# Between two graph layers: group 2 turned and projected ahead of any sums, masks moved, biases added sooner, first stackings per pair of heads

### What does this kernel compute?

```python
# layer 0: clipped attention, a softmax per chunk of 256 keys, the chunks summed
q, k, v = (x @ W.T + b for each)                      # (H, N, 64)
scores = clip(q @ k.T / 8, -10, 10); scores = where(adj == 0, -10, scores)
attn = softmax(scores over each chunk of 256 keys)
out = (sum over chunks of attn @ v) @ Wo.T + bo + x
x = layernorm(x + (layernorm(out) * gamma + beta))
# layer 1: graph attention
Wh = x @ W; e = leaky_relu(a_src . Wh_i + a_dst . Wh_j, 0.2)
alpha = softmax(where(adj != 0, e, -inf)); h = elu(alpha @ Wh)
x = layernorm(x + h)
```

### What does the change do?

The first group's q and k parts are stacked and awaited per pair of heads rather than per head, and V's first piece is no longer split around the first scores. On TensorE group 2 is turned and projected ahead of all sums. GpSimd adds the biases of groups 2 and 3 earlier (group 3's ahead of the provisional powers) and makes the low parts of piece 0 and the products of piece 1 between the two roots. VectorE's masks move behind both residuals, and fewer stand ahead of group 3's output. ScalarE applies group 2's last norm first and makes steps 8 to 11 behind group 3's copies.

```diff
 stackings of the first group (queues of SyncE and ScalarE)
-            def stack_first(p):
-                sp.wait_ge(s_qkl, QK.index(("Q", 0, p)) + 1)
-                q_parts(0, p, 0)
-                sp.wait_ge(s_hi, 2 * p + 2)
-                k_part(sp, 0, p, 0, 0)
-                q_parts(0, p, 1)
-                k_part(sp, 0, p, 1, 0)
             for p in range(FT):
-                stack_first(p)
+                stack_q(0, p)
+                stack_k(0, p)
                 for e in range(2):
                     for k in range(2):
-                        k_part(sp, tg, p, e, k)
+                        if tg or e == 0:
+                            k_part(sp, tg, p, e, k)
             def stack_first_k(p):
-                for e in range(2):
-                    k_part(act, 0, p, e, 1)
+                for k in range(2):
+                    k_part(act, 0, p, 1, k)
 TensorE, layer 0
             def scores0(k):
-                if k < H:
-                    pe.wait_ge(s_first[h], 4 * DMA)
-                elif c == 0:
-                    pe.wait_ge(s_qst[h // 2], 4 * DMA * g)
-                elif g == 0 and c % 2 == 0:
-                    pe.wait_ge(s_kst[h // 2], 4 * DMA * (c // 2))
+                if c == 0:
+                    pe.wait_ge(s_qst[h // 2], 4 * DMA * (g + 1))
+                if g == 0 and c % 2 == 0:
+                    pe.wait_ge(s_kst[h // 2], 4 * DMA * (c // 2 + 1))
-            side(("V", 0, 0), 0, 2)
+            side(("V", 0, 0))
             for k in range(UNITS):
                 scores0(k)
-                if k == 0:
-                    side(("V", 0, 0), 1, 2)
-                elif k in PIECE_AT:
+                if k in PIECE_AT and k:
 GpSimd
-                if g == 1 and u in (2, 6):
-                    add_biases(0, u // 4)
+                if g >= 1 and u in (2, 6):
+                    add_biases(g - 1, u // 4)
-                if u in (30, 31) and 1 <= g < NG - 1:
-                    add_biases(g, u - 30)
+            for i in range(2):
+                add_biases(NG - 1, i)
             pool.wait_ge(s_xy0, 2)
             ...
             products(0)
             for i in range(2):
-                add_biases(NG - 1, i)
-            products_low(0)
-            for i in range(2):
                 add_beta(NG - 1, i)
             pool.wait_ge(s_x1, NG - 1)
             roots(GT, s_lnf)
+            products_low(0)
+            products(1)
             roots(GT, s_ln2)
             ones_of_wh(NG - 2)
             pool.wait_ge(s_x1, NG)
-            whole(1)
+            products_low(1)
             ones_of_wh(NG - 1)
 TensorE, between the layers
-            sums(0, 1)
             for f in range(FT):
                 side(("T2", NG - 2, f))
-            sums(1, 2)
             side(("AB", NG - 2, 0))
             for i in range(2):
                 side(("Wh", NG - 2, i))
-            sums(2, 3)
             side(("AT", NG - 2, 0))
-            sums(3, 4)
+            sums(0, 3)
             for f in range(FT):
                 side(("T2", NG - 1, f))
-            sums(4, 5)
+            sums(3, 4)
             side(("AB", NG - 1, 0))
             ...
             side(("Wh", NG - 1, 1))
-            sums(5, 8)
+            sums(4, 8)
 ScalarE, between the layers
+            post(NG - 2, PER_G)
             act.wait_ge(s_tt, TURNS.index(("T1", NG - 1, 1)))
             side(("T1", NG - 1, 1))
+            step(0)
             w_high(0)
-            step(0)
-            step(1)
-            post(NG - 2, PER_G)
             act.wait_ge(s_x1, NG - 1)
-            step(2)
-            step(3)
             for f in range(FT):
                 side(("T2", NG - 2, f))
-            step(4)
-            step(5)
+            for m in range(1, 6):
+                step(m)
             for i in range(2):
                 side(("Wh", NG - 2, i))
             side(("AT", NG - 2, 0))
             step(6)
             step(7)
-            step(8)
-            step(9)
             for f in range(FT):
                 side(("T2", NG - 1, f))
-            step(10)
             w_high(1)
-            step(11)
+            for m in range(8, 12):
+                step(m)
 VectorE, between the layers
             def post_last():
                 for i in range(2):
                     resid(("Wo", g, i))
                     dve.wait_ge(s_rs, 2 * g + i + 1)
                     statistics(z, (2 * i, 2 * i + 1), 2 * i)
-                    if i == 0:
-                        masks(0, 2)
                 dve.wait_ge(s_x1, g)
                 variances(GT)
+                masks(0, 2)
                 ...
-                masks(2, 3)
+                copy_ab(("AB", NG - 2, 0))
                 settled()
                 ...
-                copy_ab(("AB", NG - 2, 0))
                 settled()
                 statistics(z, range(GT))
                 variances(GT)
-                masks(3, 6)
+                masks(2, 4)
                 dve.wait_ge(s_ln2, NG)
             ...
             post_last()
-            masks(6, 9)
+            masks(4, 8)
             ...
-            masks(9, 10)
+            masks(8, 9)
             ...
-            masks(10, 11)
+            masks(9, 11)
```

More of the change, by code:

```diff
@@ L342, in build @@
         s_kst = [sem(f"k_stacked{p}") for p in range(FT)]
-        s_first = [sem(f"first_parts_stacked{h}") for h in range(H)]
         s_qst = [sem(f"q_stacked{p}") for p in range(FT)]
@@ L446, in k_part @@
             src = parts_of(("K", tg, p))[D * e:D * e + D, 1, k, :].rearrange("p (c n) -> p c n", c=2)
-            engine.dma_start(k16[D * k:D * k + D, 2 * tg:2 * tg + 2, 2 * p + e, :],
-                             src).then_inc(s_kst[p] if tg else s_first[2 * p + e], DMA)
+            engine.dma_start(k16[D * k:D * k + D, 2 * tg:2 * tg + 2, 2 * p + e, :], src).then_inc(s_kst[p], DMA)
         @block.sync
@@ L498, in stack_q @@
                 for e in range(2):
-                    q_parts(g, p, e)
+                    for k in range(2):
+                        sp.dma_start(q16[D * k:D * k + D, g % 2, :, 2 * p + e, :],
+                                     parts_of(("Q", g, p))[D * e:D * e + D, 0, :, :]).then_inc(s_qst[p], DMA)
             def store_a(g):
@@ L1051, in high @@
                         before = -1
-                    if before == 0:
-                        for e in range(2):
-                            act.wait_ge(s_first[e], 4 * DMA)
-                    elif before >= 2:
-                        act.wait_ge((s_qst, s_kst)[s][before % 2], 4 * DMA * (before // 2))
+                    if before >= 0:
+                        act.wait_ge((s_qst, s_kst)[s][before % 2], 4 * DMA * (before // 2 + 1))
                     nc.scalar.activation(parts_of(job)[:, s, 0, :], o, ACT.Identity,
```

### What does the profiler show before the change?

How to read it: one execution, slowest core, us unless ns; L and a number is a source line. 1 busy time by engine, 2 the same in 40 slices (tenths; PEclk the granted TensorE clock), 3 DMA queues, 4 the chain that set the end, 5 groups by cost and what they waited for, 6 DMA issues and landing times.

```text
span 574.5 us, 21552 instructions; the slowest of 8 cores (570.4 to 574.5 us)
## 1 busy us (share of the span) xinstructions
PE 504.5 (88%) x9166; PEld 418.7 (73%) x9166; DVE 480.9 (84%) x899; ACT 467.3 (81%) x931; POOL 291.0 (51%) x199
## 2 busy tenths in 40 slices
PE   3899999889877799879899978698999989999982
PEld 2677777567555468657667656597999989999981
DVE  1678988889899888899889898594989788999975
ACT  1488888798888797889997979757998989898693
POOL 0266556588998968998968896541000000000101
PEclk9999999999999899999999998898999999999997
DMA  7631424531323222123231131110021332100013
GB/s 201 177 118 52 134 75 121 120 105 51 102 74 103 84 76 66 49 76 110 77 105 46 40 41 36 38 39 2 5 58 41 78 92 40 39 22 22 5 39 110
DMA packets 32367, 41.13 MB, mean 72 GB/s; under 512 B 2768, under 2 KB 20880, under 8 KB 32272
## 3 DMA queue, kind: packets, MB, share of 16 engines
q1 hardware_dynamic: 30720, 38.97, 25.1%
q10 hardware_dynamic: 1552, 0.79, 0.5%
HBM read 29.23 MB, written 4.23 MB: 58 GB/s over the span
## 4 chain that ended last, share of the span: by engine, by line
PE 49%; DVE 19%; ACT 17%; issue 9%; DMA 3%; POOL 2%; SPq 1%; DVEq 0%; POOLq 0%; ACTq 0%
PE ps L987 12%; PE ps L937 10%; PE ps L918 8%; PE ps L992 7%; DVE room L1482 7%; ACT room L1091 5%; ACT room L1183 4%; PE ps L848 4%; PE ps L805 4%; ACT ps L1131 3%; DVE room L1536 3%; DVE edge L1298 2%; PE ps L809 2%; DMA room<-room 2%; DVE room L1507 2%
## 5 line engine op out<-in xcount | busy, mean ns | idle before, releaser
L622 POOL TENSOR_TENSOR room<-room 128x1024 f16<-128x1024 f32 x111 | 215.2, 1946 | 84.6 <-ACT room L1091 84.5
L937 PEld LDWEIGHTS ps<-room 128*128 128x128 bf16 (+1 forms) x4096 | 140.2, 99 | 61.3 <-issue 38.9
L1091 ACT ACTIVATE room<-room,consts 128x1024 f32<-128x1024 f32 x128 | 149.4, 1167 | 42.7 <-DVE room L1482 41.6
L987 PE MATMUL ps<-room 128*128 128x130 bf16 (+3 forms) x2048 | 167.4, 213 | 11.4 <-DVE room L1536 11.1
L937 PE MATMUL ps<-room 128*128 128x65 bf16 (+1 forms) x4096 | 146.9, 195 | 31.9 <-DVE room L1507 27.7
L1482 DVE SCALAR_TENSOR_TENSOR room<-ps,clip_hi 128x1024 f32<-128x1024 f32 x128 | 155.1, 1212 | 17.3 <-PE ps L918 15.6
L1183 ACT ACTIVATE room<-adj_in,ab 128x1024 bf16<-128x1024 f32 (+1 forms) x144 | 141.3, 1047 | 15.2 <-DVE room L1536 12.8
L987 PEld LDWEIGHTS ps<-room 128*128 128x128 bf16 x2048 | 130.2, 98 | 13.7 <-issue 7.0
L992 PE MATMUL ps<-room,edge 128*128 128x65 bf16 x1504 | 134.2, 194 | 0.0
L918 PE MATMUL ps<-room 128*128 128x512 f16 x512 | 133.2, 383 | 1.0 <-DMA room<-room 1.0
L992 PEld LDWEIGHTS ps<-room,edge 128*128 128x128 bf16 x1504 | 116.0, 97 | 0.0
(11 more groups left out here) (120 smaller groups left out, 479.0 us busy)
## 6 DMA issues: line engine op xcount, KB each, us to landing
adj_in<-adjT SPq DMA_DIRECT2D x32, 512.0 KB, 4.1
room<-room SPq DMA_DIRECT2D x32, 128.0 KB, 2.5
adj_in<-a_scratch SPq DMA_DIRECT2D x16, 256.0 KB, 4.3
xt_wh<-xT SPq DMA_DIRECT2D x4, 512.0 KB, 7.0
xk<-x SPq DMA_DIRECT2D x4, 512.0 KB, 5.5
x_scratch<-xk SPq DMA_DIRECT2D x4, 512.0 KB, 3.3
xt_wh<-x_scratch SPq DMA_DIRECT2D x4, 512.0 KB, 3.8
room<-room SPq DMA_DIRECT2D x28, 64.0 KB, 2.4
```

Of the source, the lines that this page charges most:

```text
L622: nc.gpsimd.tensor_tensor(probs_lo[:, k % LOWS, :, :], probs[:, k % PROBS, :, :], probs_hi[:, k % PROBS, :, :], ALU.subtract).then_inc(s_l ...
L937: last = nc.tensor.matmul(ps[:, context_bank(k), t * DV:t * DV + width], p[:, slot, j, t * P:t * P + P], v[:, c, h, j, :], start=(j == 0 a ...
L987: last = nc.tensor.matmul(o[:, 0:DX if both else DV], g_bufs[:, m % 4, tok], w[:, h, jt, 0:DX if both else DV], start=first, stop=False, s ...
L1091: nc.scalar.activation(probs[:, k % PROBS, :, :], probs[:, k % PROBS, :, :], ACT.Exp, scale=0.125, bias=consts[:, 0:1]).then_inc(s_e0, 1)
```

### What were the times without the change?

| | before |
|---|---|
| time, median of 3 runs | 577.21 us |
| profiled execution | 576.34 us |
| its span (slowest core) | 574.5 us |
| PE, DVE, ACT, POOL busy | 88%, 84%, 81%, 51% |
| PE idle before sums, for masks (L987 on L1536) | 11.1 us in all |
| chain that ended last: PE, DVE, ACT, issue | 49%, 19%, 17%, 9% |

### What happened to the run time?

The edit saved 0.65% of the run time.

The changed kernel took 573.57 us (median of 10 runs, 572.96 at the lowest), the kernel before 577.39 us in as many: ratio 0.9935, 95% interval 0.992 to 0.995, so 3.8 us faster. (In some executions the cores of a die ran at a lower granted clock and took longer; they are left out of every ratio, and where nearly every execution had such a die, the mean span of the cores with a granted clock above 0.97 is given in place of a ratio, for the kernel before as well.)

The account below looks back on a forecast made before the run. It took group 3's chain at the layer seam as the bound, TensorE being full afterwards: 6.1 us sooner, minus 1.3 for one more sum and 1.5 for GpSimd, net 3.3 us; forecast 574.0 us, range 570.6 to 577.2.

Parts of the forecast that it names:

- Node scores 6.1 us sooner: Between the layers: group 3's node scores start at about 383.4 us instead of 389.51, 6.1 us sooner.
- 1.5 us for meetings with GpSimd: Between the layers: GpSimd's products and piece 1 low parts fall beside VectorE's masks and slow things, estimated cost 1.5 us.
- The same 11.3 us from the second residual to the output: VectorE's chain at the seam: from second residual to group 3's output still 11.3 us, so output at 380 us.
- forecast 4.7: VectorE at the seam: second residual directly follows the first, at about 368.6 us instead of 373.28, 4.7 us sooner.
- the strongest way to a slower kernel: TensorE starves at about 376 to 380, clock falls, GpSimd stretches VectorE, start adds 1 us: 579 us; slower chance 0.09.
- Turning and copies behind step 7 instead of 9: ScalarE at the seam: group 3's copies wait behind fewer steps; output at 380 us, node scores at about 383.4.
- One sum more left behind them, 1.3 us: TensorE after group 3's node scores: one more sum of 32 matmuls remains to be done, costing 1.3 us.
- The start, counted as 0: Kernel start: later first scores offset by both heads coming without half of V between; net gain 0 us.
- forecast 0.4: Kernel start: first scores wait for eight transfers of a pair, perhaps 0.4 us later.

### Why was the prediction right in its time, and which steps were wrong?

The forecast was 574.0 us, faster; measured were 573.57 us against 577.39. The sum was right, most of its terms were not, and they cancelled: that the total came within 0.5 us is in good part luck.

- **Main cause of the outcome.** Between the layers the kernel before had ScalarE make four steps of layer 1 (one instruction for each tile of neighbours), 4.26 us in one block, from about when group 3's output was ready up to the copies of its turned form, on which node scores, projection and maximum hang. TensorE was idle for 1.8 us meanwhile, and on the page's core it worked off what followed at a granted clock of 0.71. From the start of the turning to the copies it took 3.1 us before and 0.7 us after the change, which is 2.5 us won. Moving just two of these steps behind the copies in the kernel before gave 573.33 us, ratio 0.9932, as much as the whole change (0.9935); the sums of layer 1 went on 4.4 us sooner. In the change the same queue is emptied twice: group 2, turned and projected first, lets ScalarE make steps 6 and 7 by the time the output is ready, and steps 8 and 9 stand behind. With these two put back into the changed kernel the sums went on only 0.3 us later, and the kernel stayed 2.9 us faster than before by the mean span of the cores with a granted clock above 0.97. Either way is enough; they do not add up. (That it is group 2's early projection which frees steps 6 and 7 is read from the traces, where the second of them ends 1.9 us behind the output before and 0.1 us after; it was not tried by itself.)
- **"Node scores 6.1 us sooner", less 1.5 us for meetings with GpSimd: wrong.** They came 1.3 us sooner (27.1 to 25.8 us from the copy of group 3's first turned half, mean of eight cores).
- **"The same 11.3 us from the second residual to the output": this step failed.** The second residual did come 3.9 us sooner (forecast 4.7), the output only 0.5 us. (The forecast counted five masks in this stretch before and four after; both kernels have four.) The 1.5 us set down for GpSimd beside the masks was 3.5 us, and beside other instructions: the masks ran at their full rate (1.29 us for two), and the four multiplications by gamma took 5.17 us in place of 1.67. With GpSimd's low parts and products out of their way they took 1.66 us, and the kernel 571.83 us, 0.9902 of before. The Trainium skill, "SBUF — State Buffer", section "Who interferes with whom", says that a VectorE instruction with two SBUF inputs contends with a GpSimd instruction that reads SBUF. This case agrees: these multiplications read two tensors from SBUF. The one that began ahead of GpSimd's low parts took 0.48 us, as all four did before, the next 2.38 us beside low parts of 2.15 us, and the last two 1.27 us beside products of 1.23 us.
- **A wait that was not foreseen.** VectorE copies group 2's node scores behind those multiplications, and TensorE needs their bank for the second half of group 2's projection: it waited 3.28 us on the page's core (2.76 us on the mean of eight), and ran that projection at a clock of 0.50, to which it had fallen 1.2 us before this wait. The prediction had named starvation, a falling clock and a stretched VectorE as the strongest way to a slower kernel. All three came, though TensorE starved for the copied node scores and not for a mask, and cost part of the gain, not all of it: with GpSimd's order put back the wait was 1.07 us on the page's core (0.85 us on the mean), and the kernel 1.7 us faster.
- **"Turning and copies behind step 7 instead of 9", 1.5 us from the output to the node scores: half of it.** They follow the end of the output by 4.2 us in place of 5.0. The copies came 2.5 us sooner behind the start of the turning, but TensorE, late and with its sums ahead of the turning, began the turning 1.9 us behind the output in place of 0.8, and its own node scores came a little later behind the copies (1.6 us in place of 1.1).
- **Left out of the sum: what follows the node scores.** From their start to the next sum it took 8.2 us before and 5.9 us after. 2.3 us more were won there, on the page's core with a clock of 1.00 in place of 0.71, and no term stood for it. Seven of eight cores fell to the lower clock there before, behind the 1.8 us of idle time, and none after the change or with just two steps moved.
- **One sum more left behind them, 1.3 us: right.** Sum 5 (counted from 0), the first that stands at the same place in both, shows it: sums go on 3.6 us sooner, and sum 5, with one more ahead of it, comes 2.2 us sooner. At sum 18 it is 3.1 us, 0.9 us of it because layer 0 ended sooner, which leaves the same 2.2 us.
- **The start, counted as 0: wrong.** It gained about 1 us. Counted from the first projection the first scores come 0.9 us later, as they wait for eight transfers (forecast 0.4), but from the scores on VectorE's fifth clip of scores comes 1.9 us sooner. With this part of the change alone the kernel took 576.03 us, ratio 0.9976. Most of it is a meeting that no longer happens: before, GpSimd began its first low part 0.4 us ahead of VectorE's making of the second chunk's edges, which then took 2.07 us; after, the edges began 0.2 us ahead of it and took 0.68 us. One wait on GpSimd in the kernel before, and nothing else, brought them to 0.68 us and the fifth clip 1.2 us nearer to the first scores. The other 0.7 us is the stacking by pairs or the undivided V; these two were not parted.

### What carries over to other kernels?

Where a result travels through an in-order engine, look at what that engine has queued between the moment when the result is ready and its use, and take that away first: two steps moved on ScalarE were worth as much (573.3 us) as a rearrangement of five engines (573.6 us). Drawing a chain ahead brings nothing if the work put in its old place stretches it: after each move, list what GpSimd reads from SBUF while VectorE is on the path. And do not add up two gains that empty the same queue.

### What was not expected of the hardware?

- Which of the two engines starts first decides: an edge instruction on VectorE (128x1024, int32 in, bf16 out) took 2.07 us when GpSimd's subtraction had begun 0.37 us ahead, and 0.68 us when it began 0.22 us ahead of the subtraction, which then took 2.22 us in place of 1.89. On all eight cores it was 1.87 to 2.07 before and 0.68 after. The Trainium skill, "SBUF — State Buffer", section "Who interferes with whom", says of VectorE's two-port modes, which `tensor_scalar` can enter, that whoever issues first gets the shared pair for the whole instruction and the other blocks; both orders agree with it.
- A multiplication of 128x256 in float32 with two SBUF inputs took 0.48 us, or as long as the GpSimd instruction that it met and a little more: 1.27 us beside one of 1.23 us, 2.38 us beside one of 2.15 us. By contrast, VectorE's subtraction of a tensor in SBUF from one in PSUM (128x512) took 0.68 us in the middle of GpSimd's low parts, no longer than elsewhere.
